# Stacked queries and keys of one head in one buffer: 10 transfers for each stack instead of 12

## The diff under test

One buffer `qk6` holds, for each head, 256 queries and then 384 key columns; `q6` and `k6` become views of it, with a head every 640 elements. Slots 0 and 3 take queries and keys of the same part, which lie side by side in `parts` as well, so they are stacked by one transfer of 632 elements a head instead of one of 256 and one of 376. The semaphore count of a full stack falls from 12 transfers to 10. The very first stack, whose keys are issued by ScalarE's queue in part, follows the same rule. The fill of the three partitions of ones, and the places of some staged weights, are written for the new layout.

```diff
-        q6 = sb("q6", [P, 4, HU, S], BF16)
-        k6 = sb("k6", [P, 4, HU, KEYP], BF16)
+        qk6 = sb("qk6", [P, 4, HU, S + KEYP], BF16)
+        q6 = qk6[:, :, :, 0:S]
+        k6 = qk6[:, :, :, S:S + KEYP]
...
-        q_stage = q6[:, 0:2, :, :].rearrange("p r h c -> p (r h c)").bitcast(F32)
-        k_stage = k6[:, 0:2, :, :].rearrange("p r h c -> p (r h c)").bitcast(F32)
+        q_stage = qk6[:, 0:2, :, :].rearrange("p r h c -> p (r h c)").bitcast(F32)
+        k_stage = q_stage[:, 8 * C:]
...
-        k6_ones = k6[KR:KM, :, :, :].rearrange("p r h k -> p (r h k)").bitcast(F32)
-        KON = 4 * HU * KEYP // 2
+        k6_ones = qk6[KR:KM, :, :, :].rearrange("p r h c -> p (r h c)").bitcast(F32).rearrange("p (x c) -> p x c", x=4 * HU)[:, :, S // 2:]
+        KON = 4 * HU
...
-        STACK = 2 * SLOTS * 16
+        BOTH = [q == k for q, k in zip(Q_PART, K_PART)]
+        STACK = (2 * SLOTS - sum(BOTH)) * 16
...
                     for slot in range(SLOTS):
                         rows = slice(slot * D, slot * D + D)
+                        if BOTH[slot] and Q_PART[slot] == part:
+                            sp.dma_start(qk6[rows, r, :, 0:FC], parts[:, m, part, :]).then_inc(d_stack[r], 16)
+                            continue
                         if Q_PART[slot] == part:
                             sp.dma_start(q6[rows, r, :, :], parts[:, m, part, 0:S]).then_inc(d_stack[r], 16)
                         if K_PART[slot] == part and not (first and part < 2):
...
                     for slot in range(SLOTS):
-                        if K_PART[slot] == part:
+                        if K_PART[slot] == part and not BOTH[slot]:
                             act.dma_start(k6[slot * D:slot * D + D, 0, :, 0:KEYS], parts[:, 0, part, S:FC]).then_inc(d_stack[0], 16)
```

More of the change, by code:

```diff
@@ L518, in keys_pad @@
                 pool.wait_ge(s_xb, 4)
-                pool.memset(k6_ones[:, KON // 2:], ONES_PAIR).then_inc(s_const, 1)
+                pool.memset(k6_ones[:, KON // 2:, :], ONES_PAIR).then_inc(s_const, 1)
                 own_wait(pool, s_const, 21)
@@ L796, in vector_attention @@
         def vector_attention(dve):
-            dve.memset(k6_ones[:, 0:KON // 2], ONES_PAIR).then_inc(s_k6, 1)
+            dve.memset(k6_ones[:, 0:KON // 2, :], ONES_PAIR).then_inc(s_k6, 1)
             def weights_qkv():
```

## The program it belongs to

```
x: (32, 256, 256), ctx_2048: (32, 120, 512), 16 heads of 16 channels
xn = layernorm(x)
q, k, v = split(xn @ w_qkv.T)                    # per head 256 x 16
k = concat([ctx_k, k]); v = concat([ctx_v, v])   # 376 keys
attn = softmax((q * 16**-0.5) @ k.T); out = attn @ v
x = x + tanh(g_xattn[0]) * (out @ w_proj.T + b_proj)
x = x + tanh(g_ffn[0])   * ternary_ffn(layernorm(x))
x = x + tanh(g_xattn[1]) * depool_attention(layernorm(x), ctx_2048)
x = x + tanh(g_ffn[1])   * int8_ffn(layernorm(x))
```

## Baseline

| | before |
|---|---|
| time, median of 3 runs | 1109.1 us (1106.7 to 1109.81) |
| the profiled execution's own time, and its span | 1110.44 us, 1108.6 us |
| TensorE matmul busy, whole span | 1033.3 us (93%) |
| VectorE, ScalarE, GpSimd busy, whole span | 875.8, 798.8, 697.1 us |
| TensorE busy from 120 to 840 us (attention loop) | 706.50 of 720 us, granted clock 1.00 |
| mean share of the DMA engines from 120 to 840 us | 0.46 |
| transfers of parts on SyncE's queue | 384 into q6, 379 into k6 (medians of 3.0 and 3.2 us from issue to landing) |

### Its profile

One profiled execution on the slowest core, in us unless ns is written; L12 is line 12 of the kernel. 1 busy time (PEld: TensorE's weight loads), 2 busy tenths in 40 slices (PEclk: granted clock), 3 DMA queues, 4 the chain that ended last, 5 costly groups with the idle time before them and its releaser, 6 DMA issues. The chain is left out here.

```text
span 1108.6 us, 26277 instructions
## 1 busy us (share of the span) xinstructions
PE 1033.3 (93%) x8522; PEld 709.7 (64%) x8522; DVE 875.8 (79%) x2218; ACT 798.8 (72%) x1731; POOL 697.1 (63%) x1348
## 2 busy tenths in 40 slices
PE   4889999999999999999999999999999977999994
PEld 3456666666666666666666666666666545788873
DVE  6657778877877778877877888778877765899996
ACT  3367777777777777777777777777777746999983
POOL 6556666666666666666666666666666214677776
PEclk8689999999999999999999999999999996999997
DMA  7654444444444444444444444444443210223332
GB/s 149 94 111 106 113 107 108 107 107 104 105 104 105 104 107 116 107 105 104 109 105 107 109 111 116 106 107 109 98 97 91 77 32 20 73 93 110 95 107 81
DMA packets 159339, 111.30 MB, mean 100 GB/s; under 512 B 17698, under 2 KB 155364, under 8 KB 159204
## 3 DMA queue, kind: packets, MB, share of 16 engines
q1 hardware_dynamic: 158212, 108.89, 41.0%
q10 hardware_dynamic: 992, 0.74, 0.4%
HBM read 30.33 MB, written 16.32 MB: 42 GB/s over the span
## 5 line engine op out<-in xcount | busy, mean ns | idle before, releaser
L926 DVE TENSOR_REDUCE neg<-ms_ps 128x1 f32<-128x376 f32 x1024 | 527.2, 544 | 176.2 <-PE ms_ps L686 170.1
L1016 ACT ACTIVATE probs<-st_ps 128x512 f32<-128x512 f32 x768 | 443.2, 600 | 29.6 <-PE st_ps L676 26.2
L686 PE MATMUL ms_ps<-k,q 96*128 96x376 bf16 x1024 | 335.6, 329 | 10.5 <-DMA q<-parts 5.8
L676 PE MATMUL st_ps<-q,k 99*128 99x256 bf16 x1536 | 295.3, 274 | 14.2 <-DMA q<-negT 14.1
L676 PEld LDWEIGHTS st_ps<-q,k 99*128 99x128 bf16 x1536 | 132.8, 98 | 143.3 <-issue 41.9
L701 PE MATMUL pv_ps<-probs,v 128*32 128x256 f32 (+1 forms) x3072 | 194.5, 383 | 0.0
L724 PE MATMUL misc<-xnT,wqkvT 128*128 128x256 f32 x512 | 156.1, 388 | 1.8 <-DVE wqkvT L808 1.1
L686 PEld LDWEIGHTS ms_ps<-k,q 96*128 96x128 bf16 x1024 | 99.1, 97 | 70.4 <-DVE neg L926 43.4
L701 PEld LDWEIGHTS pv_ps<-probs,v 128*32 128x32 f32 (+1 forms) x3072 | 96.1, 110 | 55.9 <-issue 13.9
L546 POOL TENSOR_SCALAR parts<-qk 128x632 bf16<-128x632 f32 x63 | 45.2, 718 | 126.2 <-ACT qk L1084 126.2
L724 PEld LDWEIGHTS misc<-xnT,wqkvT 128*128 128x128 f32 x512 | 92.9, 196 | 6.8 <-ACT qk L1064 1.8
(11 more groups left out here) (201 smaller groups left out, 1754.9 us busy)
## 6 DMA issues: line engine op xcount, KB each, us to landing
k<-parts SPq DMA_DIRECT2D x379, 94.0 KB, 3.2
q<-parts SPq DMA_DIRECT2D x384, 64.0 KB, 3.0
out_dram<-xn SPq DMA_DIRECT2D x32, 256.0 KB, 2.2
xs<-in_x SPq DMA_DIRECT2D x31, 256.0 KB, 2.9
cx<-in_ctx SPq DMA_DIRECT2D x32, 240.0 KB, 3.8
recurrence_input<-u_in SPq DMA_DIRECT2D x32, 120.0 KB, 2.8
plug<-plugs SPq DMA_DIRECT2D x32, 120.0 KB, 3.4
powers<-gath SPq DMA_DIRECT2D x32, 120.0 KB, 2.0
```

Source lines behind the costliest of these rows:

```text
L676: mm = pe.matmul(st_ps[u % SR][:, j * S:(j + 1) * S], k6[0:KM, r, h, k * P:(k + 1) * P], q6[0:KM, r, h, :], start=True, stop=True)
L686: pe.matmul(ms_ps[t][:, 0:KEYS], q6[0:KR, r, h % HU, t * P:(t + 1) * P], k6[0:KR, r, h % HU, 0:KEYS], start=True, stop=True).then_inc(s_ms, 1)
L926: dve.tensor_reduce(neg[:, m, t, h % HU:h % HU + 1], ms_ps[t][:, 0:KEYS], AX.X, ALU.max, negate=True).then_inc(s_red, 1)
L1016: act.activation(probs[:, u % PR, :], st_ps[u % SR][:, :], ACT.Exp).then_inc(s_exp, 1)
```

## Forecast, written ahead of the run

TensorE was taken to set the attention loop's pace, busy 706.5 of 720 us, so only its waits could be won. The sum was 1109.1 - 12 + 2 = 1099 us, range 1092 to 1107 us.

## Measured

The edit saved 1.3% of the run time.

The changed kernel takes 1093.35 us (median of 4 runs, 1092.36 to 1094.28), the kernel before 1107.98 us with one more run beside it: a ratio of 0.9867, 95% interval 0.9847 to 0.9886. The profiled execution took 1093.88 us with a span of 1092.1 us.

What follows compares the result with a forecast made beforehand.

Steps and rivals of the forecast that it cites:

- the place in the queue: SyncE's queue, attention loop: maxima mostly ready, but their transfer issued behind the first stack's last transfer, begun 8.67 us earlier.
- lighter DMA traffic: Follow-up rival, DMA engines: fewer transfers and packets land the maxima sooner; half the gain, about 1100.5 us, merging either stack alone.
- the layout is harmless: Score matmuls: no matmul gets smaller; only the opposing case had the new head stride cost a little in matmul reads.
- The case named against the forecast: SyncE's queue: merged transfer holds it about as long as two, maxima no sooner, about 1113 us; slower given 0.06.
- The advance of 1.28 us: SyncE's queue: two issues fewer per stack at 0.64 us each send the maxima 1.28 us sooner.
- the loss that was expected where SyncE waits for the second part of the split: In some stacks SyncE already waits there (13 times, 9.4 us), so the maxima go only about 0.64 us sooner.
- 11 us were put on the wait for the maxima: Attention loop: of TensorE's 14.1 us in 22 waits for the negated maxima, 11 us would be won.
- The 2 us taken off: Attention loop: TensorE may meet its next wait a little earlier, so 2 us of the gain is lost.
- The 1 us put on the first stacks: At the start: of TensorE's 5.8 us in two waits for the stacks, perhaps 1 us would be won.

## Looking back

### Why the prediction held, and what it mis-sized

The main cause: the transfer that brings the negated row maxima of the first half of the heads into the stack (the block of partitions that holds the queries and keys for the score matmuls) stood in SyncE's queue directly behind the twelve issues that fill a stack, at 0.64 us each, and TensorE, which paces the attention loop, waited 14.1 us in all for it. With two issues fewer ahead of it the wait is 0.7 us. That is 13.4 us of the 14.6 us between the medians (1107.98 and 1093.35 us).

- **That it is the place in the queue** was read from waits alone before, and the runs show it from both sides. With nothing merged, and only this transfer issued ahead of the last two of the stack, the kernel took 1097.43 us (ratio 0.988) and the wait was 0.7 us. With the merged transfers in the stack behind it, the ratio was 0.9996 and the wait 12.1 us; with them in the stack ahead of it, 0.9865 and 0.5 us. Both of these moved the same number of packets, to one, so lighter DMA traffic is not the cause.
- **That the layout is harmless** held: with the shared buffer alone, and 12 transfers, the ratio was 1.000 (0.998 to 1.002), and the mean matmul of either score was unchanged. The case named against the forecast (a merged transfer that holds the queue as long as the two it replaces) did not occur: its issue took 0.59 us for 158 KB.
- **The advance of 1.28 us** (two issues fewer at 0.64 us each) was sized as if only SyncE held the transfer back. It came 0.59 us sooner on average, counted from the first issue of the stack (9.05 to 8.46 us); then ScalarE's copy of the maxima sets the time, and SyncE stands idle for 1.08 us in front of the issue. The trace before already held this bound: when SyncE sent the maxima they had lain ready for 0.62 us on average (1.56 us at most), so nothing done to the queue alone could bring them forward by more. It was still enough, because TensorE had waited for this lateness: after, the transfer goes out within 0.03 us of the copy in 27 of 28 iterations, and the wait is 0.7 us. The forecast set 1.28 us against the mean wait of 0.64 us (14.1 us in 22 waits) and did not look at how long the data lay ready; that this was long enough was luck, as far as its working goes. Taking two more issues out of this stack should bring no more, though no run tried it: the transfer can't go out before its data are there. For the same reason the loss that was expected where SyncE waits for the second part of the split did not matter.
- **The terms of the sum**: 11 us were put on the wait for the maxima, it gave 13.4. The 2 us taken off, for TensorE to lose again at some next wait, were not needed: in the loop it idles 0.43 us of 720, so no other wait took its place. The 1 us put on the first stacks was 0.1 (5.8 to 5.7 us). So 1099 us was forecast and 1093.35 measured, inside the range but near its lower end. The wait was bounded by rows (at most 14.1 us); discounting it without a row that showed a next wait was the weak step.
- **The spans of the two profiles differ by more**, 16.5 us. Of these, 13.0 us are idle time of TensorE and 3.5 us its busy time, with 8522 matmuls in both (1033.3 and 1029.8 us busy). With the wait gone, TensorE was idle for 61.2 to 62.5 us in three kernels (the change, the first stack alone merged, and nothing merged with the maxima sent two issues earlier), and with the wait there for 72.7 to 75.3 us in three, while its busy time varied from 1029.8 to 1037.3 us across both groups. The busy time seems to go with the clock at the start: in the first 120 us the mean granted clock was 0.76 and then 0.99 in the profile before, 0.83 and 1.00 in the one after (between the levels of 1.2 and 2.4 GHz), and 713 matmuls were done instead of 675. The clock there does not follow the merging: with nothing merged and the maxima sent earlier it was 0.83 and 1.00, again with 713 matmuls, and with the first stack alone merged it was 0.77 and 0.97, with 671, though the wait was gone in both. What is left of the medians' difference beside the 13.4 us, 1.2 us, is smaller than the spread of the kernel before (1104.38 to 1114.61 us in 19 runs), and was not traced.

The Trainium skill, in "Perfetto Trace Analysis", section "Optimizing DMA Performance", lists a sequencer whose track is solid with DMA slices among the ways of being DMA-bound, and names large descriptors as the remedy. The trace agrees on the first, for a stretch: from 419.36 to 428.80 us SyncE's queue issued with no gap above 0.10 us, while the DMA engines were busy for 0.59 of that stretch and 0.46 of the loop. On the remedy the runs say that sending one small transfer two issues earlier, with nothing made larger, did as well as the larger transfers, within the intervals (ratios of 0.988 and 0.987).

### What to carry to other kernels

When the engine that sets the pace waits for a small transfer, look at what stands ahead of it in its queue and how long its data had been ready when it was issued: if they lay ready, the cost is the issues ahead of it, and moving it up or merging those is worth up to the wait itself. Count the gain by that wait, and the advance by the time that the data lay ready, since the release of the data holds the transfer next. Merging transfers in the same queue where no engine waits behind them was worth nothing here (ratio 0.9996).

### What the runs showed of the hardware that was not expected

With the same bytes and fewer packets, the DMA engines were busy longer. These are the lines of the kernel after; before, queue q1 moved 158212 packets and 108.89 MB at a share of 41.0%:

```profile
q1 hardware_dynamic: 140068, 109.07, 49.6%
...
qk<-parts SPq DMA_DIRECT2D x253, 94.0 KB, 3.6
qk<-parts SPq DMA_DIRECT2D x128, 158.0 KB, 3.6
qk<-parts SPq DMA_DIRECT2D x256, 64.0 KB, 3.5
```

As the same share of 16 engines' span, that is 0.410 x 16 x 1108.6 = 7270 us of engine time before and 0.496 x 16 x 1092.1 = 8670 us after, and the transfers of 64 and 94 KB, whose sizes did not change, land in 3.5 and 3.6 us instead of 3.0 and 3.2. The layout alone stayed at 41.1%, 3.0 and 3.2 us, and with half of the merged transfers it was 44.6% and 45.8%; so it comes with the merged transfers of 1264 bytes a row. But most of it lies in the packets that were not merged: in the packet records of the traces a packet of 512 bytes took 39 ns on average before and 54 ns after, one of 752 bytes 53 and 71 ns, while one of 1264 bytes took 102 ns, 9 more than the two it replaces together (92 ns). Why was not tried; that the same bytes are issued in less time and so overlap more is one possibility that no run here shows or rules out. No cost showed here, since TensorE's wait for the stacks did not grow.
